# Two more groups of the second product by quarter products, and residuals of the last three groups in places of their own

## The edit

Seven of the eight groups go by quarters, and only the first, the one whose last tiles are held in PSUM, stays plain. ScalarE rounds whole groups from the start, and no longer scales one output tile of a plain group. VectorE makes the differences of the first quarter group between the outputs of the plain one, makes the fourth weight sum inside that group, and takes the second product of that group late. A quarter group's first product waits for half of the rounded pairs. The residuals of the last three groups are loaded into places of their own, freed by groups 1 and 2, with semaphores of their own, and SyncE issues loads, fetches and stores in a new order, in which the pieces of the last group and its residual come ahead of the store of group 5.

```diff
--- before.py
+++ after.py
@@ -112,9 +112,10 @@
 
 SECOND_UNCHECKED = 2
 ORDER = (LAST, 3, 0, 1, 2, 5, 6, 7)
-BY_QUARTERS = (2, 3, 4, 5, 6)
-PLAIN = (0, 1, 7)
+BY_QUARTERS = (1, 2, 3, 4, 5, 6, 7)
+PLAIN = (0,)
 HALF_F = FT // 2
+FIRST_OWN = 5
 QUARTER_BANKS = ((0, 1, 2), (4, 5, 6))
 TAKEN = 5
 FIRST_BANK = (0, 1, 2, 3, 0, 1, 6, 4, 5, 2, 3, 0, 1, 6, 4, 5)
@@ -248,11 +249,12 @@
         last_tiles = FT - len(HELD)
         last_keep = part(0, last_tiles * GTOK).rearrange("p (f t) -> p f t", f=last_tiles)
 
-        xb_pair = [part(at, KT * GTOK).rearrange("p (k t) -> p k t", k=KT)
-                   for at in (last_tiles * GTOK, 0)]
+        slot_1, slot_2 = keep_at + keep_words, keep_at + 2 * keep_words
+        xb_at = ([last_tiles * GTOK, 0, last_tiles * GTOK, 0, last_tiles * GTOK]
+                 + [slot_1 + 2 * KT * GTOK, slot_1 + 3 * KT * GTOK, slot_2])
 
         def xb(n):
-            return xb_pair[n % 2]
+            return part(xb_at[n], KT * GTOK).rearrange("p (k t) -> p k t", k=KT)
 
         quarter_words = keep_words // QUARTERS
         assert KT * GTOK == quarter_words and last_tiles * GTOK == 3 * quarter_words
@@ -461,7 +463,8 @@
         y_acc = sem("y_acc")
         y_half = sem("y_half")
         y_ready = sem("y_ready")
-        xb_landed = [[sem(f"xb_landed{n}_{k}") for k in range(KT)] for n in range(2)]
+        xb_landed = [[sem(f"xb_landed{n}_{k}") for k in range(KT)]
+                     for n in range(2 + GROUPS - FIRST_OWN)]
         xb_begun = sem("xb_begun")
         xb_ready = sem("xb_ready")
         y_stored = [sem(f"y_stored{k}") for k in range(KT)]
@@ -471,6 +474,9 @@
         xTk_v = xT.rearrange("(k p) (g t) -> g k p t", p=P, t=GTOK)
         w1_v = w1.rearrange("(i a p) d -> i p a d", a=4, p=P)
         w2_v = w2.rearrange("(i p) f -> i p f", p=P)
+
+        def landed_of(n):
+            return xb_landed[n % 2 if n < FIRST_OWN else 2 + n - FIRST_OWN]
 
         def load_flag(engine):
             return engine.value_load(redo_flag[:, :], min_val=0, max_val=P)
@@ -572,17 +578,18 @@
                     nc.sync.dma_start(spill[s, :, n * piece:(n + 1) * piece],
                                       keep_flat[:, at:at + piece]).then_inc(spilled[n], 16)
 
+            def quarters_to(g):
+                return BY_QUARTERS.index(ORDER.index(g)) + 1
+
             def fetch(k):
                 s, n = k // QUARTERS, k % QUARTERS
                 if k < 2:
                     sp.wait_ge(relu_ready, PAIRS - len(OWN))
                     sp.wait_ge(own_ready, len(OWN))
-                elif k < 2 + QUARTERS:
-                    sp.wait_ge(relu_ready, 2 * (PAIRS - len(OWN)))
-                    sp.wait_ge(own_ready, 2 * len(OWN))
                 else:
 
-                    sp.wait_ge(quarter_made, 7 if k < 2 + 2 * QUARTERS else 14)
+                    held = 3 if k < 2 + QUARTERS else 0 if k < 2 + 2 * QUARTERS else 1
+                    sp.wait_ge(quarter_made, 7 * quarters_to(held))
                 sp.wait_ge(spilled[n], 16 * SPILL)
                 if s > 0:
                     sp.wait_ge(fetched[n], 16 * s)
@@ -596,10 +603,12 @@
 
             def load_again(n):
 
+                if n >= FIRST_OWN:
+                    sp.wait_ge(quarter_made, 7 * (quarters_to(1) if n < GROUPS - 1 else quarters_to(2)))
                 for d in range(KT):
-                    if n > 1:
+                    if 1 < n < FIRST_OWN:
                         sp.wait_ge(y_stored[d], (n - 1) * 16)
-                    nc.sync.dma_start(xb(n)[:, d], xTk_v[tokens(ORDER[n]), d]).then_inc(xb_landed[n % 2][d], 16)
+                    nc.sync.dma_start(xb(n)[:, d], xTk_v[tokens(ORDER[n]), d]).then_inc(landed_of(n)[d], 16)
 
 
             sp.wait_ge(acc_ready, GROUPS * PAIRS)
@@ -608,15 +617,32 @@
             sp.wait_ge(relu_ready, 1)
             sp.wait_ge(own_ready, 1)
             load_again(1)
-            fetches = {0: (2, 3), 1: (4, 5), 2: (6, 7), 3: (8,), 4: (9,), 5: (10, 11)}
             fetch(0)
             fetch(1)
-            for n in range(GROUPS):
-                store(n)
-                if n + 2 < GROUPS:
-                    load_again(n + 2)
-                for k in fetches.get(n, ()):
-                    fetch(k)
+            store(0)
+            load_again(2)
+            store(1)
+            load_again(3)
+            fetch(2)
+            fetch(3)
+            store(2)
+            load_again(4)
+            fetch(4)
+            fetch(5)
+            fetch(6)
+            store(3)
+            load_again(5)
+            fetch(7)
+            fetch(8)
+            load_again(6)
+            store(4)
+            fetch(9)
+            fetch(10)
+            fetch(11)
+            load_again(7)
+            store(5)
+            store(6)
+            store(7)
             for d in range(KT):
                 sp.wait_ge(y_stored[d], 16 * GROUPS)
 
@@ -657,7 +683,7 @@
             pool.wait_ge(scales2_ready, 1)
             for n in range(GROUPS):
                 for d in range(KT):
-                    pool.wait_ge(xb_landed[n % 2][d], n // 2 * 16 + 16)
+                    pool.wait_ge(landed_of(n)[d], n // 2 * 16 + 16 if n < FIRST_OWN else 16)
                     nc.gpsimd.tensor_scalar(xb(n)[:, d], xb(n)[:, d], bq2[:, d:d + 1], None,
                                             ALU.add).then_inc(xb_ready, 1)
 
@@ -1034,10 +1060,7 @@
                     for d in range(KT - 1):
                         if f == 0:
 
-                            if g == len(PLAIN) - 1:
-
-                                pe.wait_ge(y_ready, Y_RING + (BY_QUARTERS[-2] + 1) * KT)
-                            elif g > 0:
+                            if g > 0:
                                 pe.wait_ge(y_ready, Y_RING + PLAIN[g - 1] * KT + d + 1)
                         second_product(g, f, d)
                 pe.wait_ge(y_half, g + 1)
@@ -1078,27 +1101,29 @@
 
             def products_by_quarters(i):
                 g = ORDER[BY_QUARTERS[i]]
-                pe.wait_ge(whole_made, (i + 1) * PAIRS)
                 chain_at, plain_at, other_at = QUARTER_BANKS[i % 2]
+                pe.wait_ge(whole_made, i * PAIRS + PAIRS // 2)
                 if i == 1:
-                    pe.wait_ge(y_ready, Y_RING + (PLAIN[1] + 1) * KT)
+                    pe.wait_ge(y_ready, Y_RING + (PLAIN[0] + 1) * KT)
                 elif i > 1:
                     pe.wait_ge(y_ready, Y_RING + (BY_QUARTERS[i - 2] + 1) * KT)
                 quarter_product(chain_at, w2_part(0, 0), whole_part(g, 0, 0), first=True)
+                pe.wait_ge(whole_made, (i + 1) * PAIRS)
                 quarter_product(plain_at, w2_part(1, 0), whole_part(g, 1, 0), first=True)
                 pe.wait_ge(w2_sums, 2)
                 pe.wait_ge(whole_sums, 4 * i + 2)
                 pe.wait_ge(quarter_taken, TAKEN * i + 1)
                 quarter_product(chain_at, w2_sum(1), whole_sum(g, 2))
                 quarter_product(other_at, w2_sum(0), whole_sum(g, 1), first=True)
+                pe.wait_ge(w2_sums, 3)
+                pe.wait_ge(whole_sums, 4 * i + 3)
+                pe.wait_ge(quarter_taken, TAKEN * i + (3 if i > 0 else 2))
+                quarter_product(chain_at, w2_sum(2), whole_sum(g, 3))
                 pe.wait_ge(w2_sums, 4)
-                pe.wait_ge(whole_sums, 4 * i + 3)
-                pe.wait_ge(quarter_taken, TAKEN * i + 3)
-                quarter_product(chain_at, w2_sum(2), whole_sum(g, 3))
-                pe.wait_ge(quarter_taken, TAKEN * i + 4)
+                pe.wait_ge(quarter_taken, TAKEN * i + (4 if i > 0 else 3))
                 quarter_product(other_at, w2_sum(3), whole_part(g, 1, 1))
                 pe.wait_ge(whole_sums, 4 * i + 4)
-                pe.wait_ge(quarter_taken, TAKEN * i + 5)
+                pe.wait_ge(quarter_taken, TAKEN * i + (5 if i > 0 else 4))
                 quarter_product(chain_at, w2_part(1, 1), whole_sum(g, 4))
 
             for n in range(GROUPS):
@@ -1411,35 +1436,16 @@
                     nc.scalar.activation(whole_ints(g, pair), hidden_source(g, 2 * pair),
                                          ACT.Relu, scale=s_hid_inv[:, 0:1]).then_inc(whole_made, 1)
 
-            def scale_output(i):
-
-                d = KT - 1
-                act.wait_ge(hq_used, HQ_RING + i * FT + FT)
-                act.wait_ge(y_ready, Y_RING + PLAIN[i] * KT)
-                nc.scalar.mul(y_scaled[:, :], bank[:, 4 + d, :],
-                              s2_bits[:, d:d + 1]).then_inc(y_half, 1)
-
             ring_pair(0, 2)
             ring_pair(0, 6)
             whole_pairs(0, 0, 2)
             act.wait_ge(scales2_ready, 1)
             ring_pair(0, 10)
-            whole_pairs(0, 2, 4)
+            whole_pairs(0, 2, 5)
             ring_pair(0, 14)
-            whole_pairs(0, 4, 6)
-            ring_pair(1, 2)
-            scale_output(0)
-            ring_pair(1, 6)
-            whole_pairs(0, 6, 8)
-            ring_pair(1, 10)
-            ring_pair(1, 14)
```

(64 more changed lines are left out.)

## The computation

```python
def rnn(x, h0, Wx, Wh, b):
    xW = jnp.einsum('ntd,dh->nth', x, Wx) + b
    step = lambda prev_h, xw_t: tanh(xw_t + prev_h @ Wh)
    # N, T = 128, 128: the 4096 tokens run as 128 chains of 32 steps in the kernel
def quant_linear(x, w, b):
    xq, s_in = quant_act_uint8(x)              # round, clip to 0..255, one scale
    wq, s_w = quant_weight_int8_perchannel(w)
    bq = quant_bias_int32(b, s_in, s_w)
    return jnp.einsum('btd,fd->btf', xq, wq) + bq
h = jax.nn.relu(quant_linear(x_rnn, w1, b1))
y = x + quant_linear(h, w2, b2)
```

## Baseline

| what | value |
|---|---|
| time, median of 3 runs | 477.6 us (477.08 to 477.7) |
| the profiled execution, its own time | 477.68 us |
| its span | 475.9 us |
| TensorE busy | 466.0 us (98%) |
| VectorE busy | 328.8 us (69%) |
| ScalarE busy | 251.1 us (53%) |
| GpSimd busy | 98.6 us (21%) |
| granted TensorE clock | 1.00 |
| chain that ended last, by engine | PE 94%, DVE 3%, ACT 2%, DMA 1% |

### Profiler output for the unedited kernel

The page is one execution under the profiler, slowest core; times in us unless marked ns, Lnnn a source line. Parts: engine busy times, 40 slices in busy tenths (PEclk is TensorE's granted clock), DMA queues, the critical chain, the costliest instruction groups (busy, mean ns, idle before and its releaser), DMA issues.

```text
span 475.9 us, 8959 instructions
## 1 busy us (share of the span) xinstructions
PE 466.0 (98%) x3239; PEld 348.5 (73%) x3239; DVE 328.8 (69%) x545; ACT 251.1 (53%) x467; POOL 98.6 (21%) x69
## 2 busy tenths in 40 slices
PE   8999999999999999999979999999999999999997
PEld 3588888888999999999956444444444447888863
DVE  2789965467444454554587899988778886888862
ACT  0326454554333332332379888888884966991010
POOL 2833381210000000000000000000000674556650
PEclk9999999999999999999999999999999999999999
DMA  8983522110348100000000067740001588897784
GB/s 288 387 303 130 218 96 90 45 44 1 64 101 167 21 1 0 0 0 0 1 1 1 4 276 320 288 178 0 0 0 46 178 307 324 320 326 264 256 276 181
DMA packets 38174, 65.50 MB, mean 138 GB/s; under 512 B 19056, under 2 KB 19200, under 8 KB 34560
## 3 DMA queue, kind: packets, MB, share of 16 engines
q1 hardware_dynamic: 37472, 64.04, 39.2%
q10 hardware_dynamic: 576, 1.05, 0.7%
q0 software_dynamic: 96, 0.01, 0.0%
HBM read 39.93 MB, written 20.97 MB: 128 GB/s over the span
## 4 chain that ended last, share of the span: by engine, by line
PE 94%; DVE 3%; ACT 2%; DMA 1%; issue 1%; DVEq 0%; ACTq 0%
PE bank L888 21%; PE bank L685 18%; PE bank L1072 13%; PE bank L722 12%; PE bank L728 12%; PE bank L1019 8%; PE bank L712 4%; PE bank L770 3%; PE bank L748 1%; DMA arena<-x_t 1%; ACT arena L1260 1%; DVE slot_max L1635 1%; DVE arena L1629 1%; ACT arena L1266 0%; DVE arena L1887 0%
## 5 line engine op out<-in xcount | busy, mean ns | idle before, releaser
L661 POOL TENSOR_SCALAR arena<-arena,bq 128x512 f32<-128x512 f32 x32 | 57.8, 1818 | 307.1 <-DVEq L1969 275.2
L888 PE MATMUL bank<-arena,w_words 128*128 128x512 f16 (+1 forms) x512 | 112.3, 379 | 0.0
L1266 ACT ACTIVATE arena<-bank,bq,s_bits 128x512 f32<-128x512 f32 (+1 forms) x126 | 90.1, 766 | 21.2 <-PE bank L888 15.5
L888 PEld LDWEIGHTS bank<-arena,w_words 128*128 128x128 f16 x512 | 49.6, 98 | 57.9
L1847 DVE TENSOR_REDUCE hid_parts<-arena 128x1 f32<-128x1024 f32 x60 | 70.7, 1217 | 12.6 <-ACT arena L1266 12.3
L722 PE MATMUL bank<-arena 128*128 x512 | 63.5, 277 | 0.0
L728 PE MATMUL bank<-arena 128*128 x512 | 62.4, 275 | 0.0
L722 PEld LDWEIGHTS bank<-arena 128*128 128x128 f32 x512 | 59.7, 192 | 0.6 <-issue 0.4
L728 PEld LDWEIGHTS bank<-arena 128*128 128x128 f32 x512 | 59.7, 192 | 0.0
L685 PE MATMUL bank<-arena,w_words 128*128 128x256 f32 x224 | 53.3, 382 | 0.0
L1584 DVE TENSOR_TENSOR bank<-bank,arena 128x128 f32<-128x128 f32 x80 | 24.0, 300 | 35.7 <-PE bank L728 26.9
(11 more groups left out here) (118 smaller groups left out, 476.4 us busy)
## 6 DMA issues: line engine op xcount, KB each, us to landing
spill<-arena SPq DMA_DIRECT2D x12, 1024.0 KB, 3.9
arena<-spill SPq DMA_DIRECT2D x12, 1024.0 KB, 7.7
arena<-w SPq DMA_DIRECT2D x8, 1024.0 KB, 5.2
arena<-x_t SPq DMA_DIRECT2D x32, 256.0 KB, 3.6
y_t<-arena SPq DMA_DIRECT2D x32, 256.0 KB, 6.0
arena<-x_t SPq DMA_DIRECT2D x7, 1024.0 KB, 9.6
arena<-wx SPq DMA_DIRECT2D x4, 256.0 KB, 5.1
arena<-x_t ACTq DMA_DIRECT2D x4, 256.0 KB, 5.8
```

Source lines behind the costliest of these rows:

```text
L661: nc.gpsimd.tensor_scalar(xb(n)[:, d], xb(n)[:, d], bq2[:, d:d + 1], None, ALU.add).then_inc(xb_ready, 1)
L888: return nc.tensor.matmul(bank[:, at, :], w1t[:, k, f * P:(f + 1) * P], states_in[:, k, :], start=(k == 0), stop=(k == KT - 1))
L1266: return nc.scalar.activation(out[:, cols], bank[:, at, cols], ACT.Identity, bias=bq1[:, f:f + 1], scale=s1_bits[:, f:f + 1])
```

## A guess before measuring

TensorE was taken to set the time where the change acts. The terms -3.8 - 1.8 + 0.8 + 1.2 + 0.7 = -2.9 us led from 477.6 to 474.7 us, range 472.8 to 477.6 us.

## Measured

New time over old: 0.9971, so close to no change.

The changed kernel takes 476.26 us in the median against 477.58 us for the kernel before. The ratio is 0.9971, with a 95% interval of 0.9963 to 0.9980, which is 1.4 us less (1.0 to 1.8 us). It is faster, by about half of the 2.9 us forecast. On another chip, beside other runs of the kernel before, it took 475.88 us against 477.95 us (ratio 0.9953, 0.9939 to 0.9967), 2.1 us less. The profiled execution took 475.08 us, 1.2 us under its median, and has a span of 472.9 us.

What follows compares the result with a forecast made beforehand.

Steps and rivals of the forecast that it cites:

- Two groups with fewer columns: On TensorE, two more groups go from 64 matmuls of 512 columns to 112 of 256, 13.9 to 12.0 us each: 3.8 us saved.
- Outputs after the last matmul: At the end, four VectorE outputs taking 2.73 us give way to one last taking of 0.87 us: 1.8 us saved.
- Stores closer together: At the end, the last four stores are issued closer together, so 0.8 us of the saving comes back.
- Waits at the start: First quarter group's fourth difference about 0.4 us late on VectorE, the next group's first taking about 0.8 us: 1.2 us lost.
- Transfers: Last group's pieces, issued about 14 us earlier and needed by about 460 us: 0.7 us added for what still waits.
- The doubt: Transfers might stay the limit, last pieces landing near 462 us, TensorE waiting some 5 us: 479 us; with weaker forms, chance 0.15.

## Looking back

### Why the forecast had the direction and twice the size

The change made the kernel faster by 1.4 us (1.0 to 1.8 us), from 477.58 to 476.26 us; the forecast said 2.9 us, to 474.7 us. The main cause of the gain is that a group by quarters keeps TensorE for 12.23 us and a plain group for 13.8 us, so two groups give 3.2 us, of which 0.8 us is lost in waits at the start. The main error of the forecast is a saving that did not exist: 1.8 us on the outputs after the last matmul.

Term by term, with the traces:

- **Two groups with fewer columns, forecast 3.8 us, measured 3.2 us.** The mechanism was right, TensorE sets the pace throughout. The size was off mostly because a quarter group was read as 12.00 us from a 12.00 us slice with 112 matmuls in it. The slice counts matmuls that overlap its edges. From start to start a group is 12.23 us, in both kernels; 560 matmuls took 61.13 us. The Trainium skill's page "TensorE: Matmul & The Clock Gate", section "Back-to-back issue gap", gives N/2.4 + 2.5 ns for a single matmul of N columns at the full clock, an estimate of 109.2 ns for 256 columns and 215.8 ns for 512. The trace, at a granted clock of 1.00, agrees: 12.23 us / 112 = 109.2 ns and 13.81 us / 64 = 215.8 ns. The same section says that in a stream of weight loads and matmuls this is too much for 512 columns, and gives 131 ns for them. This trace is such a stream and has 215.8 ns, and the measurement decides.
- **Outputs after the last matmul, forecast 1.8 us saved, measured nothing.** This is the step that failed. The forecast read one timeline row of 2.73 us with four outputs at the end as work behind the last matmul; the chain of waits, too, leaves TensorE at the start of that row, at 470.44 us. But TensorE ran on to 472.38 us. The last three hidden tiles were multiplied tile by tile of the output, so that an output was made while the next tile was still computed. With three of the four outputs left out, the kernel took 477.54 us against 477.57 us. One output of 0.75 us was left after the last matmul, and one taking of 0.88 us is left now. With the last group alone by quarters the kernel fell by 1.1 us (0.7 to 1.6 us), not by the 2.9 us that this reading gave.
- **Stores closer together, forecast 0.8 us lost, measured 0.2 us.** From the last matmul to the end is 3.7 us against 3.5 us, with one output or one taking in it either way. That the 0.2 us lie in the stores was not tested by itself.
- **Waits at the start, forecast 1.2 us, measured 0.8 us.** Both places were foreseen: the fourth difference of the first quarter group (0.5 us, forecast 0.4) and the first taking of the next (0.3 us, forecast 0.8). The first was not VectorE's load but its order: with the fourth weight sum moved into an idle gap of VectorE the wait stayed, and with the difference moved ahead of two takings it went (6.98 us instead of 7.50 us, 0.5 us off the stage). The second stayed at 0.3 us, with VectorE busy without a gap in front of it.
- **Transfers, forecast 0.7 us lost, measured nothing.** The last pair was rounded 4.4 us before it was wanted. The doubt was well placed all the same: with the last two pieces fetched behind a store and behind the last residual, their old place, TensorE waited 3.0 us and the kernel took 479.75 us, 2.2 us over the kernel before in the same place.

The sum of the measured terms is -3.2 + 0.8 + 0.2 = -2.2 us, and this is what the traces show from the start of the second product to the end: 106.3 us before, 104.1 us after, 104.2 us on another chip. The second group alone by quarters gave 0.8 us there, and the last group alone 1.4 us, which add up.

Between these 2.2 us and the 1.4 us of the medians lie two things. Time minus span was 1.80 us on average in the kernel before (1.75 to 1.87) and 2.16 us in the changed one (2.11 to 2.21): 0.37 us that the trace does not see. It is not the new semaphores (the kernels with only one of the two groups changed have them and stay at 1.80 and 1.85 us), not the number of TensorE's matmuls, and not the length of VectorE's and ScalarE's programs (each padded to that of the changed kernel, the difference stayed at 1.80 us). Its cause stays open. The other 0.4 us lie ahead of the change or in chance: the second product began anywhere from 368.8 to 370.8 us in traces whose work up to there is the same. Two things make up this spread, when the stretch of matmuls before it began (265.5 to 266.8 us) and a standstill of TensorE behind a jump (none in some traces, 0.4 to 0.8 us in others); the changed kernel has traces with and without the standstill. On another chip the medians differed by 2.1 us (1.6 to 2.9 us by the ratio) and those of the spans by 2.4 us. Which share of the 0.4 us is chance was not settled.

The range of 472.8 to 477.6 us held the time, and the likeliest value missed it by 1.6 us. Of these, 0.7 us lie in the second product, 2.9 us forecast against 2.2 us measured, and 0.9 us outside it. That the 0.7 us are so few is luck. The outputs (1.8 us) and the pace of the groups (0.6 us) made the forecast 2.4 us too hopeful, and the three costs that it put too high (stores 0.6, waits 0.4, transfers 0.7 us) gave 1.7 us of that back.

### What to carry to other kernels

Before a gain is put on what follows the last instruction of an engine, read where that engine really ends: the chain of waits steps over at the first thing released, and a timeline row that joins four instructions does not say that they ran after it. Take the pace of an engine from the starts of equal pieces, not from the count in a slice. When a wait stays though the engine that is waited for has idle time, look at the order of its instructions, since a short step may stand behind one that must wait.

### What the runs showed of the hardware

- 96 matmuls that never run, in code that TensorE jumps over, cost the kernel before 1.8 us (1.2 to 2.5 us). The trace has a standstill of 1.51 us right behind the jump, where the kernel before had none in its trace; of twelve further traces seven had 0.4 to 0.8 us and five none. The Trainium skill's page "Runtime: NRT & Kernel Launch", section "Instruction fetch mechanics", says that a taken branch out of the window already fetched has to wait for the fetch of its target. The gap behind the jump agrees with that; that the fetch is the cause was not tested further.
- Splitting each 512-column matmul in two of 256 cost 14.00 us against 13.8 us a group, 109.4 ns against 216 ns a piece: hardly anything for twice the instructions, though the weights were loaded for each half.
- The transfer engines moved 396 and 417 GB/s in two stretches of 12 us of loads, stores and fetches together (share 1.03), where the kernel before had 322 and 327 GB/s (share 0.88 and 0.93) from 404 to 428 us and 330 GB/s from 380 to 392 us. In the 4 us from 380 to 384 us the kernel before reached 426 GB/s (share 1.01) as well, so the rate itself was there under the old order too; the new order keeps it up for longer.
